# Projection biases: from matmuls of 32 rows to row additions on VectorE and POOL

**Profile.** The page is one execution under the profiler, slowest core; times in us unless marked ns, Lnnn a source line. Parts: engine busy times, 40 slices in busy tenths (PEclk is TensorE's granted clock), DMA queues, the critical chain, the costliest instruction groups (busy, mean ns, idle before and its releaser), DMA issues.

```text
span 2656.5 us, 50191 instructions
## 1 busy us (share of the span) xinstructions
PE 2576.8 (97%) x17448; PEld 2056.3 (77%) x17448; DVE 1962.5 (74%) x5499; ACT 1904.9 (72%) x4284; POOL 715.1 (27%) x1065
## 2 busy tenths in 40 slices
PE   4999999999999999999999999999999999999997
PEld 3877877787877878778787787878777787777875
DVE  5867867868587786867768587685877868676776
ACT  2767947768587775858768587685867859574777
POOL 1222141322313222132322313223132321413221
PEclk7999999999999999999999999999999999999999
DMA  3312212122031221203122121221302113021122
GB/s 114 72 25 49 49 29 60 41 48 49 24 77 29 53 45 46 67 17 72 33 51 54 26 63 41 48 49 40 68 22 58 39 44 69 17 49 24 26 62 58
DMA packets 85081, 126.68 MB, mean 48 GB/s; under 512 B 15264, under 2 KB 34144, under 8 KB 84832
## 3 DMA queue, kind: packets, MB, share of 16 engines
q1 hardware_dynamic: 84832, 123.47, 19.7%
HBM read 14.36 MB, written 8.39 MB: 9 GB/s over the span
## 4 chain that ended last, share of the span: by engine, by line
PE 88%; DVE 6%; ACT 2%; issue 2%; POOL 1%; SPq 1%; DMA 0%; ACTq 0%; DVEq 0%; POOLq 0%
PE bank L1220 17%; PE bank L1222 17%; PE bank L1221 17%; PE bank L1279 15%; PE bank L1294 8%; PE bank L1271 8%; PE bank L1299 2%; PE bank L1262 2%; PE bank L1332 1%; PE bank L1239 1%; DVE probs L1028 1%; ACT probs L789 1%; SPq L616 1%; DVE PT L1039 1%; ACT PT L798 1%
## 5 line engine op out<-in xcount | busy, mean ns | idle before, releaser
L789 ACT ACTIVATE probs<-probs,few 128x512 f32<-128x512 f32 x1024 | 731.3, 718 | 90.1 <-DVE few L1028 86.5
L1028 DVE CUSTOM_DVE_ANT_0 probs<-bank,mask 128x512 f32<-128x512 f32 x1024 | 674.9, 683 | 61.0 <-PE bank L1279 26.0
L1279 PE MATMUL bank<-ident,probs 128*128 128x128 f32 x4096 | 588.6, 273 | 11.0 <-ACT probs L789 8.6
L1279 PEld LDWEIGHTS bank<-ident,probs 128*128 128x128 f32 x4096 | 483.9, 141 | 94.4 <-issue 25.4
L1271 PE MATMUL bank<-stack 96*128 96x512 f32 x1024 | 422.3, 453 | 0.7 <-DMA stack<-qk 0.5
L798 ACT ACTIVATE PT<-bank 128x512 f32<-128x512 f32 x640 | 360.0, 594 | 61.8 <-PE bank L1299 35.4
L1039 DVE COPY PT<-bank 128x512 f32<-128x512 f32 x384 | 262.8, 688 | 95.9 <-PE bank L1279 67.2
L709 POOL TENSOR_TENSOR feat<-o,feat 128x256 fp32r<-128x256 f32 x128 | 95.2, 744 | 632.7 <-ACT feat L811 614.8
L1220 PE MATMUL bank<-feat,W 128*128 128x512 f32 x640 | 258.6, 404 | 0.3
L1294 PE MATMUL bank<-PT,vh 128*32 128x256 f32 x4096 | 254.6, 383 | 2.5 <-DVE PT L1039 1.4
L1222 PE MATMUL bank<-feat,W 128*128 128x512 f32 x640 | 253.3, 396 | 0.0
(11 more groups left out here) (117 smaller groups left out, 5091.5 us busy)
## 6 DMA issues: line engine op xcount, KB each, us to landing
stack<-qk SPq DMA_DIRECT2D x768, 128.0 KB, 2.4
res<-in_x_dram SPq DMA_DIRECT2D x16, 512.0 KB, 3.8
out_dram<-res SPq DMA_DIRECT2D x16, 512.0 KB, 3.0
PT<-in_adj_dram SPq DMA_DIRECT2D x1, 1024.0 KB, 5.7
PT<-in_L_gnn_w_w_dram SPq DMA_DIRECT2D x2, 512.0 KB, 6.9
raw<-in_L_gnn_w_qkv_dram SPq DMA_DIRECT2D x1, 768.0 KB, 9.6
vh<-in_L_gnn_w_w_dram SPq DMA_DIRECT2D x1, 512.0 KB, 8.1
res<-in_L_gnn_u_w_dram SPq DMA_DIRECT2D x2, 256.0 KB, 8.1
```

Of the source, the lines that this page charges most:

```text
L789: k = act.activation(p, p, ACT.Exp, bias=least[:, t % P_RING:t % P_RING + 1], scale=-1.0, accum_out=sums[:, grp % 2, q * HG + h:q * HG + h ...
L1028: k = dve.tensor_tensor_reduce(out=probs[:, t % P_RING, :], in0=place("scores", t)[:, :], in1=mask[:, half * QT + q, :], scale=1.0, scalar ...
L1279: k = pe.transpose(place("transpose", t)[:, m * P:(m + 1) * P], probs[:, t % P_RING, m * P:(m + 1) * P], ident[:, :])
```

**Starting point.**

- median of 3 runs: 2658.07 us (2657.05 to 2658.81)
- the profiled execution's own time: 2658.25 us
- its span in the trace: 2656.5 us
- TensorE (PE) busy: 2576.8 us, 97%, 17448 matmuls
- VectorE (DVE) busy: 1962.5 us, 74%
- ScalarE (ACT) busy: 1904.9 us, 72%
- GpSimd (POOL) busy: 715.1 us, 27%
- mean granted clock of TensorE: 0.991 of full speed

**Reference program.**

```python
# layer 0: norm_adj @ (x @ weight) + bias
x = _layernorm(x + _L0_gnn_ref(x, adj, L0_gnn_weight, L0_gnn_bias))
# layer 1
o = o @ w_proj + b_proj
ln = (o - mu) * rsqrt(var + LN_EPS) * ln_gamma + ln_beta
return o + ln
# layer 2: three steps of a gated recurrent unit over adj
# layer 3
out = jnp.einsum('bhqk,bkhd->bqhd', attn, v)      # v = x @ Wv + bv
return out @ Wo + bo
```

**Change tried.** The matmul with the bias rows goes, and with it the preparation of these rows. In layer 1 VectorE's copy of the projection out of PSUM becomes an addition of the row `bproj`. In layer 3 POOL adds the folded row to the residual (which is all of an item's rows) once the features of the item have been made, and VectorE's last residual sum waits for that. The tile `rows` stays as large as it was: gamma and bproj have places of their own, and one place (index 0) takes the layer 0 bias, beta and the folded row in turn, loaded by SyncE in a fixed sequence (`ROWS`), each once POOL has used the one before. The folded row is written to DRAM once in the preparation, so that it can be loaded to all partitions. The nominal durations of the scheduler change with it.

```diff
-PE_US = {"ax": 2.8, "a": 2.8, "proj1": 1.93, "proj3": 1.93, "hT": 0.36, ...
+PE_US = {"ax": 2.8, "a": 2.8, "hT": 0.36, ...
-POOL_US = {"scale": 2.35, "beta": 2.35, "out3": 0.7}
-SP_US = {"load": 0.6, "store": 0.6, "stack": 1.9}
+POOL_US = {"scale": 2.35, "beta": 2.35, "bo": 2.35, "out3": 0.7}
+SP_US = {"row": 0.6, "load": 0.6, "store": 0.6, "stack": 1.9}
...
+    ROWS = [("scale", bs[:STREAMS]), ("beta", bs[:STREAMS]), ("bo", bs[:1])]
+    for b in bs[STREAMS:]:
+        ROWS += [("scale", [b]), ("beta", [b]), ("bo", [b - STREAMS + 1])]
+    ROWS += [("bo", bs[B - STREAMS + 1:])]
+    row_at = {(what, b): n for n, (what, of) in enumerate(ROWS) for b in of}
...
+    for n, (what, of) in enumerate(ROWS):
+        add("rows", "SP", ("row", n), *([("pool", ROWS[n - 1][0], b) for b in ROWS[n - 1][1]] if n else []))
...
-            if layer == 1:
-                add(pool, "POOL", ("pool", "beta", b), ("dve",) + xT + (FT - 1,))
+            row = "beta" if layer == 1 else "bo"
+            add(pool, "POOL", ("pool", row, b), ("dve",) + xT + (FT - 1,), ("row", row_at[row, b]))
...
-            add(dve, "DVE", ("dve", "proj3", b, tp), ("pe", "proj3", b, tp),
+            add(dve, "DVE", ("dve", "proj3", b, tp), ("pe", "proj3", b, tp), ("pool", "bo", b),
...
-            sp.wait_ge(prep_dve.sem, prep_dve.at("bias31"))
+            sp.wait_ge(prep_dve.sem, prep_dve.at("lo_u5"))
+            sp.dma_start(bo_sum[:, :], raw_bo[0:1, :]).then_inc(bo_stored, 16)
+            sp.wait_ge(bo_stored, 16)
+            row_of = {"scale": b0, "beta": beta, "bo": bo_sum[0, :]}
             for key in order.by_engine["SP"]:
-                if key[0] == "load":
+                if key[0] == "row":
+                    n = key[1]
+                    if n:
+                        step = {"scale": "b0"}.get(ROWS[n - 1][0], ROWS[n - 1][0])
+                        for b in ROWS[n - 1][1]:
+                            wait_sig(sp, biased[b % STREAMS], step, b)
+                    sp.dma_start(rows[:, 0, :], row_of[ROWS[n][0]].partition_broadcast(P)).then_inc(row_loaded, 16)
+                elif key[0] == "load":
...
             def biases(b, what):
...
-                    wait_sig(pool, feat_lo[j], f"x1{FT - 1}", b)
-                r, step = {"scale": (0, "b0"), "beta": (2, "beta")}[what]
-                i = pool.tensor_tensor(res[j][:, :, :], res[j][:, :, :], wide(r, NT), ALU.add)
+                    wait_sig(pool, feat_lo[j], f"x1{FT - 1}" if what == "beta" else f"x3{FT - 1}", b)
+                pool.wait_ge(row_loaded, 16 * (row_at[what, b] + 1))
+                i = pool.tensor_tensor(res[j][:, :, :], res[j][:, :, :], wide(0, NT), ALU.add)
...
-            act.wait_ge(prep_dve.sem, prep_dve.at("bo"))
-            prep_act.raised_by(act.activation(bias_hi, raw_bias, ACT.Copy), "bias_hi")
...
-            dve.wait_ge(prep_act.sem, prep_act.at("bias_hi"))
-            prep(dve.tensor_tensor(bias_lo, raw_bias, bias_hi.bitcast(F32), ALU.subtract), "bias_lo")
...
             def residual(b, name, tag, tp, after):
...
+                if name[0] == "proj3":
+                    wait_sig(dve, biased[j], "bo", b)
...
             def proj1(b, tp):
...
-                k = dve.tensor_copy(v_v[j][:, sl, :], place("proj1", b, tp)[:, :].rearrange("p (t d) -> p t d", t=2))
+                k = dve.tensor_tensor(v_v[j][:, sl, :], place("proj1", b, tp)[:, :].rearrange("p (t d) -> p t d", t=2),
+                                      wide(2, 2), ALU.add)
...
-            def row_product(name, src, w, tp, plus=None):
-                if plus is not None:
-                    pe.matmul(place(*name)[:, :], to_rows, plus, start=True, stop=False)
+            def row_product(name, src, w, tp):
...
-                    row_product((kind, b, tp), feat[b % STREAMS], f"o{kind[-1]}", tp, proj_bias[int(kind[-1])])
+                    row_product((kind, b, tp), feat[b % STREAMS], f"o{kind[-1]}", tp)
```

More of the change, by code:

```diff
@@ L49 @@
 VALUES_US = {1: (1.86,), 2: (0.89, 1.19)}
-PE_US = {"ax": 2.8, "a": 2.8, "proj1": 1.93, "proj3": 1.93, "hT": 0.36, "x1T": 0.36, "x2T": 0.36, "x3T": 0.36}
+PE_US = {"ax": 2.8, "a": 2.8, "hT": 0.36, "x1T": 0.36, "x2T": 0.36, "x3T": 0.36}
 ACT_US = {"scale": 0.4, "n0": 0.99, "n1": 0.99, "n2": 0.99, "n3": 0.99, "rows2": 0.95, "q": 0.55, "k": 0.55, "r": 0.61,
@@ L54 @@
           "out1": 0.34}
-POOL_US = {"scale": 2.35, "beta": 2.35, "out3": 0.7}
-SP_US = {"load": 0.6, "store": 0.6, "stack": 1.9}
+POOL_US = {"scale": 2.35, "beta": 2.35, "bo": 2.35, "out3": 0.7}
+SP_US = {"row": 0.6, "load": 0.6, "store": 0.6, "stack": 1.9}
 LATE = {"scores": 0.13, "stt": 0.11, "exp": 0.25, "transpose": 0.28, "pt": 0.25, "recip": 0.2, "rsum": 0.2, "values": 0.25,
-        "pe": 0.2, "act": 0.14, "dve": 0.2, "pool": 0.15, "load": 3.5, "store": 3.0, "stack": 2.4}
+        "pe": 0.2, "act": 0.14, "dve": 0.2, "pool": 0.15, "row": 2.0, "load": 3.5, "store": 3.0, "stack": 2.4}
 def nominal(key):
@@ L225, in adj_resnorm_kernel @@
             add(dve, "DVE", ("dve", "scale", b, t), ("act", "scale", b, t))
-        add(pool, "POOL", ("pool", "scale", b), ("dve", "scale", b, NT - 1))
+        add(pool, "POOL", ("pool", "scale", b), ("dve", "scale", b, NT - 1), ("row", row_at["scale", b]))
         for f in range(FT):
@@ L423, in adj_resnorm_kernel @@
         stack = sb("stack", [P, 2, HG, N], F32R)
-        UNDER = slice(STACKED * HD, P)
-        proj_bias = {1: stack[UNDER, 0, 0, :], 3: stack[UNDER, 0, 1, :]}
-        to_rows = stack[UNDER, 1, 0, 0:P]
         PT = sb("PT", [P, PT_RING, NT * P])
@@ L448, in adj_resnorm_kernel @@
         raw_u = [res[2][:, 0:FT, :], res[2][:, FT:2 * FT, :]]
-        raw_bias = probs[UNDER, 0, :].rearrange("p (i d) -> p i d", i=2)
-        bias_hi, bias_lo = (stack[UNDER, 1, 1 + i, :].rearrange("p (i d) -> p i d", i=2) for i in range(2))
+        raw_bo = probs[0:HD, 0, 0:D]
+        bo_sum = nc.dram_tensor("bo_sum", [1, D], F32, kind="Internal").ap()
         raw_cols = probs[:, 1, 0:3 * FT].rearrange("p (i f) -> p i f", i=3)
@@ L467, in adj_resnorm_kernel @@
         raw_loaded = sem("raw_loaded")
+        bo_stored = sem("bo_stored")
+        row_loaded = sem("row_loaded")
         turned = ("w3", "w4", "w5", "u3", "u5")
@@ L471, in adj_resnorm_kernel @@
         prep_dve = Signal(sem("prep_dve"), ["sum", "least", "some", "mask1", "mask3", *adjs, "q1", "q3", "w3", "w4", "w5", "w4-w3",
[L472 to L475, removed]
+                                            "u5", "bq", "z", "r", "c", "half", "dinv", "bo", "plain",
+                                            *(f"lo_{w}" for w in turned)])
+        prep_act = Signal(sem("prep_act"), [*adjs, "plain", *turned])
         prep_pe = Signal(sem("prep_pe"), [*adjs, *turned, "bv"])
@@ L514, in adj_resnorm_kernel @@
         norm_ready = signals("norm_ready", [f"{n}{t}" for n in norms if n != "no" for t in range(NT)])
-        biased = signals("biased", ["b0", "beta"])
+        biased = signals("biased", ["b0", "beta", "bo"])
         o_added = signals("o_added", [f"o{tp}" for tp in range(NT // 2)])
@@ L608, in adj_resnorm_kernel @@
         block = ctx.enter_context(nc.Block())
-        RAW_LOADS = 16 * (3 + 2 + 7 + 3 + 5 + 2 + 3)
+        RAW_LOADS = 16 * (3 + 2 + 7 + 2 + 1 + 5 + 3)
         @block.sync
@@ L625, in _ @@
                 raw_load(raw[:, :, c:c + w.shape[1]], w.rearrange("(k p) c -> p k c", p=P))
[L626 to L629, removed]
+            for i, b in enumerate((gamma, bproj)):
+                raw_load(rows[:, 1 + i, :], b.partition_broadcast(P))
+            raw_load(raw_bo, bo.partition_broadcast(HD))
             for to, bs_ in ((cols, (bq, bk, w3b, w4b, w5b)), (raw_cols, (u3b, u5b, bv))):
@@ L717, in biases @@
                 else:
-                    wait_sig(pool, feat_lo[j], f"x1{FT - 1}", b)
-                r, step = {"scale": (0, "b0"), "beta": (2, "beta")}[what]
-                i = pool.tensor_tensor(res[j][:, :, :], res[j][:, :, :], wide(r, NT), ALU.add)
-                biased[j].raised_by(i, step)
+                    wait_sig(pool, feat_lo[j], f"x1{FT - 1}" if what == "beta" else f"x3{FT - 1}", b)
+                pool.wait_ge(row_loaded, 16 * (row_at[what, b] + 1))
+                i = pool.tensor_tensor(res[j][:, :, :], res[j][:, :, :], wide(0, NT), ALU.add)
+                biased[j].raised_by(i, {"scale": "b0"}.get(what, what))
             def feature_lo(b, s, f, src, step):
@@ L771, in _ @@
                 prep_act.raised_by(k, name)
-            act.wait_ge(prep_dve.sem, prep_dve.at("bo"))
-            prep_act.raised_by(act.activation(bias_hi, raw_bias, ACT.Copy), "bias_hi")
-            act.wait_ge(prep_dve.sem, prep_dve.at("bias31"))
+            act.wait_ge(prep_dve.sem, prep_dve.at("lo_u5"))
             def evacuate_hi(name, dst, sig, step, bias=0.0):
@@ L948, in _ @@
             dve.wait_ge(prep_pe.sem, prep_pe.at("bv"))
-            prep(dve.tensor_tensor(raw_bias[:, 1, :], bank[1][UNDER, 0:D], raw_bias[:, 1, :], ALU.add), "bo")
```

(8 more changed lines are left out.)

**Forecast.** TensorE was taken to bound the kernel (88% of the chain of waits, 97% busy). The sum was 2658 - 33 - 0 + 4 + 3 = 2632 us, or 2625 by the larger slot; 2627 was taken, range 2612 to 2644.

**Effect.** The kernel now needs 1.4% less time.

The change took the kernel from 2658.44 to 2620.03 us: ratio 0.9857, 95% interval [0.9841, 0.9872], 38.4 us less. The profiled execution took 2621.08 us, its span is 2619.3 us, and the granted clock of TensorE is 0.989 of full speed against 0.991, so the clock has no part in it.

What follows compares the result with a forecast made beforehand.

Steps and rivals of the forecast that it cites:

- the slots of the matmuls on TensorE: TensorE's stream: each of 64 removed bias matmuls with its change-over is worth 0.52 us, 33 us less in all.
- delays behind POOL's additions: POOL's queue: 16 additions of 2.44 us can delay sums and output remainders that TensorE waits for; 4 us more.
- new waits: All engines: their order is laid out anew from the changed durations; 3 us more charged.
- a sum with a larger slot: TensorE: an earlier bias matmul came out nearer 0.63 us, which would make 40 us and an end at 2625 us.
- Preparation: Preparation: some 3 us of VectorE work goes, a DRAM round trip of about as much comes; zero net.
- The strongest rival: SyncE's queue: row loads delay stack loads, TensorE stands some 3 us in each of 16 items; 2673 us; slower overall 0.07.

**Why the prediction was right, and which terms were not.**

The prediction was 2627 us with a range of 2612 to 2644; 2620.03 us lies in it, and the direction was right. It took 33 us off for the slots of the matmuls on TensorE, put 4 us on for delays behind POOL's additions and 3 us for new waits, which is 2632, and 2627 was taken between that and a sum with a larger slot. The runs apart show two of these terms wrong in opposite directions, so the nearness of the number is in part luck.

- Main cause: 64 matmuls of 32 rows left TensorE's stream, and the scheduler, which goes by nominal durations, laid out the order of all engines for a stream without them. By the traces before and after, TensorE's busy time fell by 31.9 us (2576.8 to 2544.9) and its idle time by 5.3 (79.7 to 74.4). In steps: the matmuls alone, with the old order kept, gave 24.3 us (2658.0 to 2633.73); leaving out the preparation of the bias rows gave 2.5, and the new order 14.7 (2631.26 to 2616.58). The additions, row loads and the DRAM round trip cost 3.5: 24.3 + 2.5 + 14.7 - 3.5 = 38.0, against 38.4 measured.
- The term that was mis-sized first: the slot on TensorE, forecast at 0.52 us a matmul and 33 us in all, charged almost in full because TensorE is 97% busy and holds 88% of the chain of waits. In the old order it gave 0.38 us a matmul. The reading of the slot was nearly right, for TensorE's busy time fell by 30.2 us; the step from slot to time was not. With the matmuls gone and the order kept, TensorE's share of the chain fell to 81% and its idle time rose by 6.4 us; its waits for ScalarE's exponentials went from 8.6 to 11.9 us and those for POOL's output remainders from 5.4 to 7.1.
- The term with the wrong sign: new waits from the new order, charged 3 us, were a gain of 14.7. With the new order TensorE's share of the chain is 92%, the same two waits are 6.6 and 3.1 us, and its idle time is 10.2 us less (84.9 to 74.7). In this order the matmuls and their preparation together are worth about 40 us: the kernel before with the new order alone took 2655.73 us (2656.54 beside it with the old order, ratio 0.9997), without matmuls and preparation 2616.58 (ratio 0.9844). Less the 2.5 us of the preparation that is about 0.6 us a matmul, the whole slot and a little more.
- So the new order shows no gain by itself in the median; it lets the removal be worth its slot. Why is not settled. That it fits the shorter projections explains these two orders but not a third and a fourth: the work without the matmuls took 2634.13 us when laid out for projections of 1.2 us and 2605.28 for 1.5, against 2616.58 for 1.4. How an order falls out moves this kernel by up to 29 us, three quarters of what the whole change gave, and part of the 14.7 us may be that luck. With the 3.5 us of the additions on top, by an estimate from these runs, the change would have come out between 2609 and 2638 us in the four orders; the fastest of them would have missed the range.
- Preparation, taken for zero: the wait of the first product for its operand fell from 18.1 us to 15.7. The 3 us of VectorE's work went as forecast; the DRAM round trip cost 0.8 to 1.5 us, not 3.
- Additions and row loads, charged 4 us for delays in POOL's queue that TensorE waits for: the size of 3.5 us fits, within the noise of the two runs, but not the mechanism. TensorE's wait for POOL's output remainders is 3.1 us with and without the additions. Over the 1800 us from 414 us on, in which most of the additions and row loads lie, the kernel after loses 0.7 us against the run without them; the rest is lost before, 1.5 us of it by the first product. The strongest rival, row loads that hold SyncE's queue until the moves into `stack` come late (2673 us), did not occur: SyncE stood 571.5 us at the row loads, and TensorE waited 0.7 us for a move into `stack`.
- Why so short a matmul costs so much: with 128 rows in its place, same columns, the kernel took 2642.76 us, so 15.2 of the 24.3 us go with its 32 rows in partitions 96 to 127, around which the weight loads do not run ahead. Around the score matmuls of 96 rows in partitions 0 to 95 they do, so it is not every change of the number of rows; what about the 32 rows holds the loads is open.

**What to carry to other kernels.**

Where the order of the engines is fixed when the program is built, a removed slot and the order laid out without it have to be tried together and apart: here the slots gave 24 us in the old order and nearly 40 in the new, while the new order alone gave no gain clear of the noise. Before a gain of one per cent is put down to an edit, lay the same work out in a few other orders; here they lay 29 us apart. Look at TensorE's share of the chain after its work was cut: here it fell from 88% to 81% while its idle time rose by 6.4 us, and a new order brought it back to 92%.

**What the runs showed of the hardware.**

A single matmul of 32 rows (partitions 96 to 127) among matmuls of 128 is dearer than one of 128 rows with the same 512 columns: 0.42 us to the next start against 0.22, and 15.2 us over 64 of them. The timeline shows its weight load and the next one starting with their own matmuls instead of one matmul ahead. A matmul of 96 rows (partitions 0 to 95) among matmuls of 128 is not dearer: 0.31 us to the next start against 0.32 for a matmul of 128 rows behind the same kind of transposes, with the next load 0.20 us ahead of its matmul.

The Trainium skill, "TensorE: Matmul & The Clock Gate", section "Why this matters for your kernels", says that a single matmul with K=32 takes the same time as one with K=128. For the step from one matmul to the next in a mixed stream, this case's traces differ, and they decide.

The Trainium skill, "TensorE: Matmul & The Clock Gate", section "The mechanism", says that weight loads overlap running matmuls only when the row group differs. It also lets a load for the background weight buffer be pulled ahead. In these traces loads for the same 128 rows run one matmul ahead (134.19 before 134.30), and so do those at a change between 128 and 96 rows (133.13 before 133.33); those at a change between 128 and the 32 rows do not.
